# Output-weight scaling moved from VectorE to GpSimd, and a phase precomputation moved behind the group loop

**Profile.** The page is one execution under the profiler, slowest core; times in us unless marked ns, Lnnn a source line. Parts: engine busy times, 40 slices in busy tenths (PEclk is TensorE's granted clock), DMA queues, the critical chain, the costliest instruction groups (busy, mean ns, idle before and its releaser), DMA issues.

```text
span 2260.5 us, 23560 instructions; the slowest of 8 cores (2250.2 to 2260.5 us)
## 1 busy us (share of the span) xinstructions
PE 1179.0 (52%) x6640; PEld 739.9 (33%) x6720; DVE 746.8 (33%) x1759; ACT 574.5 (25%) x1257; POOL 102.0 (5%) x148
## 2 busy tenths in 40 slices
PE   5730355448485666648322213465656565656564
PEld 5720233325253444325101101232323333333332
DVE  0000224443434333353321001435343434344443
ACT  0000012112212231221202111253434343434443
POOL 0012000000000000000001111000000000000000
PEclk9999966667676776769556666698988898889888
DMA  4467220201000101000024444100000000000000
GB/s 117 112 106 102 47 66 1 77 22 29 1 29 1 29 13 31 1 1 1 1 42 56 65 63 62 24 6 15 5 10 10 5 15 6 14 1 19 1 19 19
DMA packets 32592, 70.12 MB, mean 31 GB/s; under 512 B 4161, under 2 KB 4434, under 8 KB 32466
## 3 DMA queue, kind: packets, MB, share of 16 engines
q0 software_dynamic: 17408, 35.66, 10.2%
q1 hardware_dynamic: 10450, 24.56, 3.8%
q10 hardware_dynamic: 4608, 8.39, 1.0%
HBM read 89.56 MB, written 8.39 MB: 43 GB/s over the span
## 4 chain that ended last, share of the span: by engine, by line
DVE 15%; DMA 11%; ACT 11%; issue 9%; PE 2%; ACTq 1%; DVEq 1%; POOL 0%; POOLq 0%
DMA w1bf<-L_ffn_W 5%; ACT csin L1066 5%; DMA w2bf<-L_ffn_W 5%; DVE t1b L1080 5%; DVE t1b L1075 5%; ACT csin L1071 4%; DVE h2r L1031 1%; DVE outr L1125 1%; DVE outr L1120 1%; DVE stats L999 1%; ACT sqscr L1004 1%; PE pb L1056 1%; PE pb L1096 1%; PE pb L1025 1%; DVE outr L1130 1%
## 5 line engine op out<-in xcount | busy, mean ns | idle before, releaser
L1096 PE MATMUL pb<-w2bf,actb 128*128 128x512 bf16 x968 | 270.8, 397 | 374.1 <-ACT actb L1085 188.2
L1056 PE MATMUL pb<-h2r,w1bf 128*128 128x256 bf16 x2048 | 291.7, 291 | 78.5 <-DMA w1bf<-L_ffn_W 73.4
L1075 DVE SCALAR_TENSOR_TENSOR t1b<-csin,p_cols,pb 128x256 f32<-128x256 bf16 x256 | 123.0, 480 | 614.4 <-ACT csin L1071 614.4
L1056 PEld LDWEIGHTS pb<-h2r,w1bf 128*128 128x128 bf16 x2048 | 212.2, 104 | 172.3 <-issue 91.2
L1096 PEld LDWEIGHTS pb<-w2bf,actb 128*128 128x128 bf16 x1024 | 87.0, 99 | 498.2 <-issue 440.6
L1085 ACT ACTIVATE actb<-t1b,b_cols 128x256 bf16<-128x256 f32 x256 | 129.9, 507 | 340.5 <-DVE t1b L1080 340.5
L434 PE MATMUL pb<-silu_cols,wmp 128*128 128x1 f32 x768 | 159.1, 337 | 93.5 <-DMA wmp<-L_wmod 78.5
L434 PEld LDWEIGHTS pb<-silu_cols,wmp 128*128 128x128 f32 x768 | 157.1, 312 | 97.2 <-issue 96.3
L1066 ACT ACTIVATE csin<-pb,sb_halfpi_col,sb_tenth_col 128x256 bf16<-128x256 f32 x256 | 140.3, 548 | 176.3 <-PE pb L1056 176.0
L651 PE MATMUL pb<-sb_id_bf,hpre 128*128 128x128 bf16 x128 | 32.9, 270 | 284.5 <-DVE h1r L656 162.1
L1080 DVE SCALAR_TENSOR_TENSOR t1b<-csin,r_cols,t1b 128x256 f32<-128x256 bf16 x256 | 123.9, 484 | 28.1 <-DVE t1b L1075 1.8
(11 more groups left out here) (141 smaller groups left out, 1214.9 us busy)
## 6 DMA issues: line engine op xcount, KB each, us to landing
wmp<-L_wmod SPq DMA_DIRECT2D x48, 384.0 KB, 3.3
w1bf<-L_ffn_W POOLq DMA_DIRECT2D x32, 256.0 KB, 4.1
w2bf<-L_ffn_W POOLq DMA_DIRECT2D x32, 256.0 KB, 3.9
OUT<-outr ACTq DMA_DIRECT2D x32, 256.0 KB, 2.0
wmp<-L_wmod POOLq DMA_DIRECT2D x16, 384.0 KB, 3.5
xbf<-L_attn_X POOLq DMA_DIRECT2D x16, 256.0 KB, 4.6
wstage<-L_attn_W_O SPq DMA_DIRECT2D x16, 256.0 KB, 3.1
wq_bf<-L_attn_Wq POOLq DMA_DIRECT2D x8, 256.0 KB, 4.5
```

The source lines that it names most:

```text
L1056: P.op("tensor", lambda e, fk=fk, dk=dk, pbh=pbh, sl=sl: e.matmul(psum[pbh][:, 0:256], w1bf[:, dk * 4096 + fk * 128:dk * 4096 + (fk + 1) * ...
L1075: P.op("vector", lambda e, pbh=pbh, cs=cs, fk=fk: e.scalar_tensor_tensor(t1b[:, cs * 256:(cs + 1) * 256], csin[:, cs * 512:cs * 512 + 256] ...
L1096: e.matmul(psum[pb][:, 0:512], actb[:, (fk % 4) * 256 + tsub * 128: (fk % 4) * 256 + (tsub + 1) * 128], w2bf[:, fk * 1024 + half * 512: fk ...
```

**Timings so far.**

| what | value |
|---|---|
| median of the runs | 2263.14 us |
| the profiled execution, its own time | 2262.08 us |
| its span, slowest core (of 2250.2 to 2260.5) | 2260.5 us |
| PE busy | 1179.0 us (52%) |
| DVE busy | 746.8 us (33%) |
| ACT busy | 574.5 us (25%) |
| POOL busy | 102.0 us (5%) |
| granted TensorE clock, mean of each core | 0.784 to 0.790 |
| retention half | about 250 to 1147 us of the span |

**Reference program.**

```python
mod = (_silu(L0_c) @ L0_wmod).reshape(L0_c.shape[0], 6, 1, -1)
sa, ca, ga, sb, cb, gb = (mod[:, 0], mod[:, 1], mod[:, 2], mod[:, 3], mod[:, 4], mod[:, 5])
ga = (2 * (ga >= 0) - 1) * jnp.maximum(jnp.abs(ga), 0.25)
...
h = _layernorm(x, axis=-1) * (1 + ca) + sa
x = x + ga * _L0_attn_ref(h, L0_attn_Wq, L0_attn_Wk, L0_attn_Wv, L0_attn_W_G, L0_attn_W_O)
# _L0_attn_ref: return jax.nn.silu(X @ W_G) * Y @ W_O, with Y the normed retention
h = _layernorm(x, axis=-1) * (1 + cb) + sb
x = x + gb * _L0_ffn_ref(h, L0_ffn_W1, ...)
# inside _L0_ffn_ref, per hidden feature:
imag = w_imag * jnp.sin(theta + hidden * 0.1)
quantum_phase = jnp.cos(theta) * w_real + jnp.sin(theta) * w_imag
q = hidden + quantum_phase * imag * 0.1
```

**Change tried.** The multiplication in `wo_premult` is issued to GpSimd instead of VectorE, with the same operands. The call of `quantum_precompute` moves from iteration 1 of the group loop to the place after the loop, ahead of `stage_W(6)`, `stage_R(7)` and `stage_W(7)`.

```diff
@@ -546,7 +546,7 @@
                     P.dma_in(wstage[:, stg * 512:(stg + 1) * 512],
                              Wo_h[dk * 128:(dk + 1) * 128, hf * 512:(hf + 1) * 512],
                              writes=[("wstg", stg)])
-                    P.op("vector", lambda e, dk=dk, stg=stg, hf=hf: e.tensor_mul(
+                    P.op("gpsimd", lambda e, dk=dk, stg=stg, hf=hf: e.tensor_mul(
                             wbf["wo"][:, dk * 1024 + hf * 512:dk * 1024 + (hf + 1) * 512],
                             wstage[:, stg * 512:(stg + 1) * 512],
                             ga_tile[:, hf * 512:(hf + 1) * 512]),
@@ -956,9 +956,9 @@
                     wo_premult(range(0, 4))
                 elif g == 1:
                     wo_premult(range(4, 8))
-                    quantum_precompute()
                 if g in mod_pieces:
                     emit_matvec_half(1, dks=mod_pieces[g])
+            quantum_precompute()
             stage_W(NG - 2)
             stage_R(NG - 1)
             stage_W(NG - 1)
```

**Outcome.** Faster: a run takes 2.0% less time than it did.

The changed kernel takes 2217.25 us (median of 8 runs, 2211.23 to 2221.69) against 2262.1 us before (8 runs beside them, 2259.47 to 2265.16): a ratio of 0.9799, 95% interval 0.9786 to 0.9813, so 45 us or 2.0% less. The profiled execution has a span of 2215.6 us on its slowest core (the eight cores: 2193.7 to 2215.6). In some executions, of any kernel, one die shows a lower granted clock and takes over 1% longer; ratios and intervals here leave these out, and it was one of four runs (2258.05 us) with the scaling on GpSimd alone.

The account below looks back on a forecast made before the run. The prediction took TensorE to set the pace in the retention half, standing still at three places. Sum: 2263.1 - 56.8 (waits) - 4 (shorter pieces) + 9.8 (precomputation behind the loop) = 2212.1 us, range 2203 to 2226.

Parts of the forecast that it names:

- The gain in front: In the first groups of the retention half: three TensorE waits go, 56.8 us, and modulation pieces run about 4 us shorter.
- the cost behind the loop: Behind the last key projection: the moved precomputation, a chain of 23.0 us, puts 9.8 us on the path.
- Three waits vanish, 56.8 us, and the pieces of the modulation product run 4 us shorter.: Retention half: TensorE waits of 23.81 and 21.77 us for modulation weights and 11.22 us for a VectorE addition go.
- The precomputation puts 9.8 us on the path behind the loop.: VectorE is free at 1034.12 and wanted at 1047.30; the 23.0 us chain would end at 1057.1, 9.8 us late.
- GpSimd is free, so the scalings cost nothing.: Output-weight scalings in the first groups: on GpSimd they no longer wait for VectorE, and its own work is small.
- The scaling takes an estimated 1 to 2 us on GpSimd.: Each 128x512 output-weight multiplication takes 1 to 2 us; eight with loads of about 3 us need 15 to 25 us.
- The forecast of the slow outcome: First modulation weights limited by transfer, nothing gained in front, precomputation wholly on the path: 2286 us; slower had chance 0.02.

**Why the prediction was right, and what was mis-sized in it.**

The prediction was 2212 us with a range of 2203 to 2226; measured were 2217.25 us. The direction, the mechanism and each term were right in kind. The gain in front was sized 2.3 us too high, the cost of the GpSimd multiplications to VectorE, 3.3 us on the profiled core, was left out, and the cost behind the loop was sized well.

The main cause of the gain: in iterations 0 and 1 the loads of the modulation weights lay on the SyncE DMA queue behind staging loads of the output weights. Those have two slots, so each from the third on waited for a scaling on VectorE, and VectorE came to the scalings only after its statistics, at 305 us. It was not busy all that time: one statistics operation stood 13.7 us for ScalarE. TensorE, which executes in order, stood for 23.8 and 21.8 us. On GpSimd, which had nothing else to do, the scalings ran as their loads landed. With the scaling moved to GpSimd and nothing else changed the kernel took 0.9852 of the time before, 33.5 us less; with the precomputation moved and nothing else it took 1.001. That the queue's order is a cause was shown with the scaling kept on VectorE, the precomputation behind the loop and the modulation loads put ahead of the staging loads: TensorE's wait for modulation weights fell from 48.3 to 6.8 us, and the kernel to 0.9894. That VectorE's lateness is the rest was shown by the same run, where TensorE now waited 13.2 and 13.9 us for VectorE.

**Three waits vanish, 56.8 us, and the pieces of the modulation product run 4 us shorter.** Right: the two stretches that hold them became 25.1 and 33.4 us shorter, together 58.5 of the 60.8 forecast. Of the third wait 1.2 us are left, for a load. The three pieces took 10.7, 10.1 and 11.3 us instead of 11.8, 11.4 and 11.5, together 2.5 us less and not 4: the last of them hardly changed. The third wait (11.2 us for the addition that frees the accumulator bank) needed both parts of the change. With the scalings gone but the precomputation left in place, this chain began on VectorE at 390.0 us and stood almost wholly in TensorE's way: the wait was 22.2 us in that run. This is the main reason why the two parts give 14 us more together than one by one.

**The precomputation puts 9.8 us on the path behind the loop.** Right, and well sized. TensorE waited 8.9 us, and the 16 matmuls behind the wait were 1.1 us slower. With the precomputation in the preamble the kernel took 10.0 us less than with it behind the loop, and this stretch 33.8 us instead of 44.0. On the two profiled cores the stretch grew by 12.9 us, from 31.0, but that overstates the change: in the same execution of the kernel before six of the eight cores took 33.7 us. The 2.7 us between are the matmuls of two cores that ran at a higher granted clock (3.61 instead of 5.30 us for the first 16). Why those two had it there isn't known.

**GpSimd is free, so the scalings cost nothing.** This step failed in a small way: I asked only whether GpSimd had time, not what runs beside it. The scalings of group 0 run while VectorE does the first statistics, and three of its operations take longer beside a GpSimd multiplication, 2.9 us in all on the profiled core; the stretch became 3.3 us longer (33.7 to 37.0). Over the eight cores of each kernel it took 33.3 to 34.8 us in the three kernels with the scaling on VectorE and 34.5 to 37.4 us in the three with it on GpSimd. Every core of the latter shows at least one lengthened operation there, no core of the former does. The page "SBUF — State Buffer" of the Trainium skill (Who interferes with whom) says that GpSimd shares a port pair with VectorE, that a VectorE operation with two SBUF inputs or in a two-port mode needs it, and that the one that comes second "fully blocks". The trace agrees, down to operations on two columns: 0.16 us became 1.02.

**The scaling takes an estimated 1 to 2 us on GpSimd.** It took 1.26 us (0.69 on VectorE). The page "GPSIMD Engine Reference" of the Trainium skill (Elementwise — side-by-side cycle accounting) gives about 2.6 cycles for an element of a two-input operation at 1.2 GHz, an estimate of 1.11 us for 512; the trace's 1.26 us is near it, and it decides. The forecast left 47 and 31 us for the eight scalings of each group before TensorE wants the weights, and that was ample: they ended at 271 and 368 us, before TensorE came at 300 and 382.

The forecast of the slow outcome (modulation weights limited by their transfer, 2286 us) is refuted by the gaps of 1 to 2 us that are left between pieces.

How near the sum came to the measured time is in part luck. It forecast 51 us less. Between the profiled cores the span fell by 44.9 us, between the medians of the eight cores of the same two executions by 48.5. On the profiled cores 10 us went against the forecast (2.3, 3.3 and 3.1 us, and 1.2 in the retention of group 0) and some 4 us in its favour, at the end of the retention half and in the feed-forward half (2.4 and 1.8 us), where no instruction changed. Over the medians the 3.1 us shrink to 0.4, the 1.2 to 0.4, and the 2.4 and 1.8 to 0.1 and 0.8: these are mostly differences between one core and another, and I claim no cause for them.

**What to carry to other kernels.**

Read a wait for a load back to when the load was issued: if an instruction ahead of it on the DMA queue waits for a buffer, the late engine is the one that frees that buffer, and moving a few small operations or swapping two groups of loads can be worth much more than they take: 33.5 us and 26 us here. Two operations in one in-order queue hide each other's cost, so price a move with the other one already moved. A chain of tiny operations (23 us here) belongs where its engine idles long (VectorE stood 109 us at the end of the preamble), not where the idle time is only half its length (13 us). Before a matmul's time in one trace is made the yardstick, look at the same matmul on the other cores: here it was 3.61 us on two and 5.30 on six.

**What the runs showed of the hardware.**

Small VectorE operations can be held to the end of a GpSimd multiplication that runs beside them: 128x2 elements in 1.02 and 1.13 us instead of 0.16 and 0.17. In the three kernels with the scaling on GpSimd, over all cores, this met each of the 33 `tensor_scalar`, `tensor_tensor` and `scalar_tensor_tensor` operations of the first statistics that began well inside such a multiplication; they took until its end, within 0.05 us. One that began 0.12 us ahead of a multiplication took its usual 0.16 us. Not held, beside the same multiplications, were the reciprocal on 128x2 (0.17 us in 11 of 11 cases), the reduction of 128x1024 (1.22 us in both kernels), and the operations that read PSUM (128x128 evictions at L656 0.40 to 0.41 us in both kernels, 128x512 ones at L687 0.69 us).

The same 16 matmuls of 128x512 at the same place took 3.61 us on two cores and 5.30 us on six in one execution of one kernel, and 6.27 to 6.45 us on all eight where TensorE had waited 8.9 us just before.
